# Attention: transposes of sums and maxima issued as matmuls in column tiles of 32 outputs

**Profile.** How to read it: one execution, slowest core, us unless ns; L and a number is a source line. 1 busy time by engine, 2 the same in 40 slices (tenths; PEclk the granted TensorE clock), 3 DMA queues, 4 the chain that set the end, 5 groups by cost and what they waited for, 6 DMA issues and landing times. The chain is left out here.

```text
span 3496.5 us, 116961 instructions
## 1 busy us (share of the span) xinstructions
PE 3174.6 (91%) x46878; PEld 2149.4 (61%) x46878; DVE 2702.0 (77%) x5989; ACT 2334.4 (67%) x4989; POOL 1778.1 (51%) x3252
## 2 busy tenths in 40 slices
PE   8989899999999999999999998999959869969960
PEld 6766455555555555555555546888747756648850
DVE  7868899999999999999999963666645548856658
ACT  5655587788777787788778885677734536635533
POOL 1441377777777777777777773111100015647751
PEclk9999899999999999999999999999979989989985
DMA  7797533333333333333333322222061123336667
GB/s 240 234 262 234 87 85 84 79 79 85 83 82 79 79 85 84 79 80 85 83 82 80 80 69 73 79 91 79 25 189 49 56 89 110 121 123 192 192 203 268
DMA packets 380532, 396.77 MB, mean 113 GB/s; under 512 B 121368, under 2 KB 294424, under 8 KB 377816
## 3 DMA queue, kind: packets, MB, share of 16 engines
q1 hardware_dynamic: 366264, 351.46, 36.7%
q0 software_dynamic: 13728, 37.83, 2.9%
HBM read 230.29 MB, written 157.25 MB: 111 GB/s over the span
## 5 line engine op out<-in xcount | busy, mean ns | idle before, releaser
L809 ACT ACTIVATE att_p<-att_st 128x512 f32<-128x512 f32 (+3 forms) x3072 | 1328.6, 492 | 391.1 <-PE att_st L715 361.8
L895 DVE TENSOR_REDUCE att_mcol<-att_ring 128x1 f32<-128x512 f32 (+1 forms) x2048 | 1235.2, 650 | 124.9 <-PE att_ring L715 117.2
L715 PE MATMUL att_st<-att_ops_more 99*32 99x512 bf16 (+3 forms) x9216 | 680.5, 327 | 4.7 <-DMA att_ops_more<-att_mpart 3.0
L715 PE MATMUL att_ring<-att_ops_more 96*32 96x512 bf16 (+3 forms) x9216 | 652.3, 329 | 2.4 <-DMA att_va_more<-values 1.6
L881 POOL TENSOR_SCALAR_AFFINE_SELECT att_p<-att_p 128x512 f32<-128x512 f32 x512 | 324.1, 633 | 378.5 <-ACT att_p L809 369.6
L762 PE MATMUL att_pv<-att_p,att_va_more 128*32 128x512 f32 (+3 forms) x4608 | 476.1, 486 | 3.9 <-POOL att_p L881 3.0
L715 PEld LDWEIGHTS att_st<-att_ops_more 99*32 99x32 bf16 x9216 | 247.8, 97 | 291.9 <-ACT att_p L809 110.4
L715 PE MATMUL att_ring<-c_mask,c_identb 128*32 128x128 bf16 x8192 | 414.1, 221 | 0.0
L715 PEld LDWEIGHTS att_ring<-att_ops_more 96*32 96x32 bf16 x9216 | 253.2, 97 | 133.6 <-issue 40.6
L715 PEld LDWEIGHTS att_ring<-c_mask,c_identb 128*32 128x32 bf16 x8192 | 228.4, 98 | 82.1 <-issue 15.0
L715 PE MATMUL att_st<-att_ops 99*32 99x512 bf16 (+3 forms) x3072 | 231.7, 329 | 6.9 <-DMA att_ops<-att_mpart 6.8
(11 more groups left out here) (299 smaller groups left out, 6642.9 us busy)
## 6 DMA issues: line engine op xcount, KB each, us to landing
att_ops_more<-parts SPq DMA_DIRECT2D x1152, 64.0 KB, 3.0
parts<-prj_pt SPq DMA_DIRECT2D x128, 384.0 KB, 3.2
att_ops<-parts SPq DMA_DIRECT2D x384, 64.0 KB, 2.9
moe_work<-moe_rows SPq DMA_DIRECT2D x79, 261.0 KB
values<-prj_vs SPq DMA_DIRECT2D x16, 1024.0 KB, 6.7
heads<-att_ofin SPq DMA_DIRECT2D x128, 128.0 KB, 2.7
ffn_os<-heads SPq DMA_DIRECT2D x16, 1024.0 KB, 4.8
moe_work<-x SPq DMA_DIRECT2D x32, 512.0 KB, 4.4
```

The source lines that it names most:

```text
L715: ins = nc.tensor.matmul(out[row:row + VC], stationary[:, row:row + VC], moving, start=start, stop=stop, tile_position=(0, row))
L809: act.activation(pr[:, g % R, b, off:GN], stp[(t * NST + n) % NS][:, off:GN], ACT.Exp, scale=SCALE).then_inc(exp_done, 1)
L895: ins = v.tensor_reduce(to[:, h, c, i % HB if c else i:(i % HB if c else i) + 1], of[:, 0:w], AX.X, ALU.max)
```

**Timings so far.**

| what | value |
|---|---|
| time, median of 3 runs | 3500.16 us |
| profiled execution, its own time | 3498.52 us |
| its span in the profile | 3496.5 us |
| TensorE busy over the span | 3174.6 us (91%), 46878 matmuls |
| VectorE busy over the span | 2702.0 us (77%) |
| ScalarE busy over the span | 2334.4 us (67%) |
| transposes of the maxima (L735) | x64, first at 357.4 us, last at 2071.9 us |
| transposes of the sums (L743) | x512, first at 407.8 us, last at 2109.6 us |

**Computes.**

```python
s1 = jnp.einsum('bhqd,bhkd->bhqk', q1, k1) * scale
s2 = jnp.einsum('bhqd,bhkd->bhqk', q2, k2) * scale
a1 = jax.nn.softmax(jnp.where(causal, s1, neg_inf), axis=-1)
a2 = jax.nn.softmax(jnp.where(causal, s2, neg_inf), axis=-1)
comb = a1 - lam[None, :, None, None] * a2
out = jnp.einsum('bhqk,bhkv->bhqv', comb, v)
```

**Patch.** Each transpose becomes an ordinary matmul with the same operands: the data to be turned is the stationary operand, the identity the moving one. In `turn_sums` each block of 128 x 128 becomes four matmuls of 32 outputs in the four column tiles, by the helper that the scores use; in `max_rows` the one transpose, which has 32 outputs, becomes one matmul in the column tile at 0.

```diff
@@ max_rows
-                nc.tensor.transpose(ring[k % NB][0:NM, 0:P], mcol[:, t % 2, 0], C["ident"][:]).then_inc(ring_ready, 1)
+                nc.tensor.matmul(ring[k % NB][0:NM, 0:P], mcol[:, t % 2, 0], C["ident"][:], start=True, stop=True, tile_position=(0, 0)).then_inc(ring_ready, 1)
@@ turn_sums
                 for b in range(HB):
-                    ins = nc.tensor.transpose(ring[k % NB][:, b * P:(b + 1) * P], ot[:, x, b * P:(b + 1) * P], C["ident"][:])
+                    ins = in_tiles(ring[k % NB][:, b * P:(b + 1) * P], ot[:, x, b * P:(b + 1) * P], C["ident"][:])
                 ins.then_inc(ring_ready, 1)
```

**After the run.** Run time went up by 0.74%.

The kernel after takes 3528.14 us (median of 10 runs, 3524.87 to 3532.28), against 3501.66 us for the kernel before in the same comparison (10 runs, 3498.04 to 3508.86): 26.5 us more, ratio 1.0074, 95% interval 1.0064 to 1.0083. The profiled execution took 3533.38 us, with a span of 3531.3 us.

What follows compares the result with a forecast made beforehand. TensorE was taken to bound the attention; its two turns add 0.44 to 0.55 us per pair, 28 to 35 us for 64 pairs, less a fifth, 22 to 28 us. Predicted 3526 us, 8 times in 10 between 3511 and 3538.

Steps and rivals of the forecast that it cites:

- an ordinary float32 matmul streams its moving columns in two passes: In both turns of a pair: a transpose is one pass over the 128 columns, its matmul replacement two.
- TensorE sets the pace, so what is added arrives.: Attention stretch: TensorE is busy 1575.50 of 1580.00 us, so time added to its stream reaches the end nearly in full.
- The price of a tiled block is that of the values' matmul of the same shape: New turn of the sums: four column tiles with 128 float32 columns take 0.22 us, so four blocks make 0.88 us.
- The column tiles save the drain of about 0.09 us.: Ahead of the old turn: draining the tiles costs 0.08 us or a little more, and goes with the change.
- +0.20 us for the turn that has no maxima ahead: Turn behind scores matmuls: 0.88 us new, less 0.68 us for the old turn with its drain, about +0.20 us.
- The maxima's turn costs +0.24 to +0.35 us.: Turn behind the maxima's transpose: about 0.75 us with drain before, 0.99 to 1.10 us after.
- A fifth of it is taken up by other waits of TensorE.: All 64 pairs: other small TensorE waits absorb an estimated fifth of the added 28 to 35 us, leaving 22 to 28.
- The strongest way to the other side: Both turns: tiled matmuls overlap at half price, 0.44 us a turn, drains go, 29 us saved, 3471 us; chance of faster 0.05.

**Why the prediction was right, and where its sizes were off.**

The main cause of the loss: an ordinary float32 matmul streams its moving columns in two passes, a float32 transpose in one, and TensorE is the engine that sets the pace of the attention. This was the prediction, made from the count of instructions in the trace (x8 for four matmuls of the values, x4 for four transposes). A pass takes 0.11 us in either form, so the four more passes cost about 0.44 us a turn, while the column tiles give back about 0.24 us of drains. Two runs show it. With the four transposes of each turn made ordinary matmuls of 128 outputs, without tiles, a turn took 1.09 us instead of 0.59 and the kernel 3555.98 us instead of 3501.13. With the tiled matmuls kept and half of the identity's columns moved, a turn took 0.45 us instead of 0.87, and the kernel 3483.9 us, 44.2 us less than the changed kernel and 17.2 less than the one before. The predicted total, 3526 us, was 2 us from the measured 3528.14. That it came so near is partly luck: the ten runs of the changed kernel alone spread over 7 us, and two terms of the sum were off, as said below.

- **TensorE sets the pace, so what is added arrives.** Right. TensorE's busy time is 1575 us of 1580 in both kernels, and the pair's period grew by 0.45 us, 29 us for 64 pairs, with 26.5 us measured.
- **The price of a tiled block is that of the values' matmul of the same shape, 0.22 us per four tiles and 128 columns.** Right: 16 matmuls take 0.87 us, forecast 0.88.
- **The column tiles save the drain of about 0.09 us.** Right, but only half of it: the turn starts 0.22 us behind the scores, formerly 0.31. A second drain of 0.09 us stood behind the last transpose (0.20 us to the scores, where passes are 0.11 us apart), and 0.06 us more between the first transpose and the second. The forecast had these inside the old turn's 0.59 us, so its net was not harmed: +0.20 us for the turn that has no maxima ahead. The median time from the start of the scores ahead of it to the start of those behind it goes from 0.92 to 1.09 us, so +0.17. The Trainium skill says in "TensorEngine Tiling (Array Packing)", Key Properties, that changing the tiling mode drains TensorE, and the trace agrees, with 0.09 to 0.10 us per change. It also lists, under Gotcha 2: Feature Incompatibilities, that column tiling excludes the transpose mode for float32 on TRN2. No run here tried the two together; by that rule, the one pass of the transpose and the four tiles aren't to be had at once.
- **The maxima's turn costs +0.24 to +0.35 us.** The mechanism was right, and its size is between two readings of the row. Before, maxima and sums take 0.65 us and the drain ahead of them 0.10, 0.75 us. After, three of the four tiles are through in 0.90 us, +0.15; the tile at 0 has the maxima's two passes on top and needs 0.19 us more, +0.34. The 0.45 us of the period less the 0.17 us of the other turn leave +0.28 us, between the two.
- **A fifth of it is taken up by other waits of TensorE.** This allowance, 6 to 7 us, was an estimate with no row behind it, and it looks too large. With ordinary matmuls of 128 outputs the two turns of a pair add 0.96 us, 61 us in all, and 54.9 arrive: a tenth is lost. In the changed kernel the period grew by 0.45 us, 29 us in all, and the interval of the measured loss is 22 to 29 us; how much of the added time is lost there isn't shown. The prediction had 0.44 to 0.55 us per pair for the two turns, of which 0.45 us is the lower end; the too large sum and the too large allowance offset each other.
- **The two parts of the change.** With the sums alone changed the kernel took 3532.84 us (+31.7), with the maxima alone 3508.57 (+7.4), and with both 26.5 more. The parts don't add up: each alone leaves transposes between tiled matmuls, with their drains, which only the two together get rid of. With the sums alone changed, the lone transpose of the maxima stands between drains of 0.10 us on either side; with the maxima alone changed, the drain ahead of them moves behind them. The sums carry the loss; the maxima's part loses by itself, and beside the sums' part it shortens the pair's period by 0.14 us (27.63 to 27.49).
- **The strongest way to the other side** was that the new matmuls cost half, 0.44 us a turn, and the kernel takes 3471 us. It didn't come: 0.87 us. With half of the columns a turn takes 0.45 us and the kernel 3483.9, faster than before, so how many columns are streamed is what decides; an ordinary float32 matmul streams them twice.

**What to carry to other kernels.**

Before a transpose in float32 is replaced by a matmul with the identity, count the passes: compare the count in the profile (x4, x8) with the matmuls that the code issues. Column tiles didn't make the passes cheaper: eight passes of 128 float32 columns are 0.11 us apart in four tiles as without tiles. What they spare is the drains between tiled and untiled work. Here that saving, some 0.3 us per turn of ordinary matmuls (1.09 + 0.09 - 0.87), was smaller than the 0.50 us that the ordinary matmuls without tiles cost over the transposes (1.09 - 0.59). A small instruction in a tile among tiled matmuls can be worth it even with a pass more, if it is the last one that forces the drains; alone it isn't.

**What the runs showed of the hardware that was not expected.**

- The four column tiles seem to take their work independently: in the changed kernel three tiles start the sums at 1027.84 us, before the tile at 0 starts its second pass of the maxima at 1027.93. A lone matmul in one tile thus costs the other three next to nothing, and puts its own tile 0.1 to 0.2 us behind.
- A float32 pass over 128 columns takes 0.11 us whether it is an untiled transpose (starts 0.109 us apart), an untiled ordinary matmul with 128 outputs (0.112 us apart), or one of four passes side by side in column tiles (0.87 us for eight rounds). A turn's time divided by its passes says more (0.59 / 4 = 0.15 us, 1.09 / 8 = 0.14), as it counts in the drain behind the last one. The Trainium skill calls the transpose mode four times faster for FP32, in "TensorE: Matmul & The Clock Gate", Terms; measured in this kernel a block takes one pass instead of two of the same length, so twice, and over a whole turn with its drains 1.09 / 0.59 = 1.8 times. And where "FP8 and Floating Point Precision", TensorE Precision Notes, in the Trainium skill gives true FP32 four passes, the traces have two matmul instructions for each ordinary float32 matmul; but a tiled group with 128 columns takes 0.22 us in float32 (1015.03 to 1015.25 us in the changed kernel) and 0.06 us in bf16 (1015.41 to 1015.47), so in time it is about four.
- Halving the streamed columns halved the turn (0.87 to 0.45 us) with 32 weight loads of about 110 ns each in both: the loads didn't set the pace.
